# Scattering expert outputs by token, so that the last stage of a routed feed-forward kernel reads contiguous pairs

## The edit

Rows in `rows_in` become 258 wide: the token's first expert and twice its number are carried along. From them and the tile's expert VectorE computes the row 2 x token + (0 or 1) of every result in a tile, and GpSimd scatters each tile with one indirect DMA into `by_token`. The last stage loads 16 contiguous pairs of 128 x 1024 on SyncE's queue. Residual loads are spread over the expert loop on SyncE, one for every two tiles; the bias of half the tiles is added before the residual is stored, of the other half in the loop. Output stores move to ScalarE's queue. The sigmoid is written over its input, b1 of seven experts is loaded at one point, and buffers are laid out anew.

```diff
-        def store_rows(j, p):
-            r = sp.value_load(tab_out[0:1, ds(j, 1)], min_val=0, max_val=(2 * MAX_TILES - 1) * P)
-            sp.wait_ge(S["e_out_made"], j + 1)
-            sp.dma_start(rows_gated[ds(r, P), :], e_out[:, p, :]).then_inc(e_stored[p], 16)
...
+        with sp.Fori(2, HALF) as i:
+            for p in range(2):
+                load_next(2 * i + p, p)
+            load_residual(i - 2)
...
+        for p in range(2):
+            sp.wait_ge(e_stored[p], counts[p])
+        for t in range(TILES):
+            if t == LAST // (TOP * H):
+                sp.wait_ge(S["e_a_done"], MAX_TILES)
+            if t >= NB:
+                sp.wait_ge(c_loaded[t % NB], 16 * (t // NB))
+            sp.dma_start(pair[:, t], by_token[TOP * t * P:TOP * (t + 1) * P, :].rearrange("(p k) h -> p k h", k=TOP))\
+              .then_inc(c_loaded[t % NB], 16)
...
+                load_b1(range(0, EXPERTS - 1))
+            if s == IMAGES + 1:
+                sp.wait_ge(scattered[(NX - 1) % NX], 64 * scatters(NX - 1))
+                load_b1(range(EXPERTS - 1, EXPERTS))
...
+        def c_store(t, b):
+            act.wait_ge(S["c_out"], t + 1)
+            act.dma_start(out[ds(t * P, P), :], result[:, b, :]).then_inc(c_stored[b], 16)
...
         def scatter(u):
+            nonlocal steps
+            pool.wait_ge(S["xn2_made"], u + 1)
+            pool.tensor_copy(xn2[u % NX][:, :, D + 1], cst[:, C_TOKEN + 2 * u:C_TOKEN + 2 * u + 2]).then_inc(S["pool_step"], 1)
...
-        pool.wait_ge(S["e_a_done"], freed)
-        pool.tensor_tensor(rstd[:, 0], neg_half[:, :], neg_half[:, :], ALU.add)
-        for t in range(TILES):
-            pool.dma_start(res_in[:, t * D:(t + 1) * D], resid[t * P:(t + 1) * P, :]).then_inc(S["c_res"], 16)
...
-            for k, rows in enumerate((top1, top2)):
-                pool.indirect_dma_start(
-                    rows[:, t * H:(t + 1) * H], None, rows_gated[0:MAX_TILES * P, :],
-                    bass.IndirectOffsetOnAxis(ap=gated_i[:, t, k:k + 1], axis=0)).then_inc(c_loaded[k][t % NB], 16)
+        for j in range(MAX_TILES):
+            pool.wait_ge(S["e_row_made"], j + 1)
+            pool.wait_ge(S["e_out_made"], j + 1)
+            pool.indirect_dma_start(
+                by_token, bass.IndirectOffsetOnAxis(ap=e_row[:, j:j + 1], axis=0),
+                e_out[:, j % 2, :], None).then_inc(e_stored[j % 2], 16)
...
         def e_low(j, p):
             dve.wait_ge(S["e_hi"], j + 1)
+            at = ds(j, 1)
+            dve.scalar_tensor_tensor(e_row[:, at], e_in[:, p, D:D + 1], tile_e[:, at], e_in[:, p, D + 1:D + 2],
+                                     ALU.not_equal, ALU.add).then_inc(S["e_row_made"], 1)
...
-            dve.tensor_tensor(e_out[:, p], e_a[:, p], e_sig[:, p], ALU.mult).then_inc(S["e_out_made"], 1)
+            dve.tensor_tensor(e_out[:, p], e_a[:, p], e_b[:, p], ALU.mult).then_inc(S["e_out_made"], 1)
```

More of the change, by code:

```diff
@@ L41 @@
 REGION = IMAGES * SIZE + P
+ROW = D + 2
 MAX_TILES = (IMAGES * SIZE * TOP + EXPERTS * (P - 1)) // P
@@ L51 @@
 C_HALO = C_TILE + MAX_TILES
-C_UP = C_HALO + 2
+C_TOKEN = C_HALO + 2
+C_UP = C_TOKEN + TILES
 C_DOWN, C_BEFORE = C_UP + P, C_UP + 2 * P
@@ L72, in shape_constants, with pad_rows, build, _build @@
     c[9:18, C_HALO + 1] = 1.0
+    c[:, C_TOKEN:C_TOKEN + TILES] = TOP * (np.arange(TILES) * P + r[:, None])
     return c
-def build(nc, x, scharr, wqT, wkT, wvT, bq, bk, bv, wgT, w1T, b1, woT, bo, consts, zeros, out):
+PADS = EXPERTS + MAX_TILES - LEAST_TILES
+def pad_rows():
+    import numpy as np
+    rows = np.zeros((PADS * P, ROW), np.float32)
+    rows[:, D] = -1.0
+    rows[:, D + 1] = TOP * (TILES * P + np.arange(PADS * P))
+    return rows
+def build(nc, x, scharr, wqT, wkT, wvT, bq, bk, bv, wgT, w1T, b1, woT, bo, consts, pads, out):
     ctx = ExitStack()
     with ctx:
-        _build(nc, ctx, x, scharr, wqT, wkT, wvT, bq, bk, bv, wgT, w1T, b1, woT, bo, consts, zeros, out)
-def _build(nc, ctx, x, scharr, wqT, wkT, wvT, bq, bk, bv, wgT, w1T, b1, woT, bo, consts, zeros, out):
+        _build(nc, ctx, x, scharr, wqT, wkT, wvT, bq, bk, bv, wgT, w1T, b1, woT, bo, consts, pads, out)
+def _build(nc, ctx, x, scharr, wqT, wkT, wvT, bq, bk, bv, wgT, w1T, b1, woT, bo, consts, pads, out):
     ds = bass.ds
@@ L112, in _build @@
     NB = 4
-    w1_hi, res_in, top1 = overlaid(
-        EXPERTS * WE, [("w1_hi", EXPERTS * WE, F32R)], [("res_in", TILES * D, F32), ("top1", TILES * H, F32)])
-    w1_lo, w1_raw_all, top2, result_all, weighed_all = overlaid(
+    w1_hi, pair_all = overlaid(
+        EXPERTS * WE, [("w1_hi", EXPERTS * WE, F32R)], [("pair", TILES * TOP * H, F32)])
+    w1_lo, w1_raw_all, result_all, weighed_all = overlaid(
         EXPERTS * WE, [("w1_lo", EXPERTS * WE, F32R)], [("w1_raw", EXPERTS * WE, F32)],
-        [("top2", TILES * H, F32), ("result", NB * D, F32), ("weighed", NB * H, F32)])
-    RES_EXPERTS = -(-TILES * D // WE)
-    assert TILES * (H + D) <= LAST and TILES * H + NB * (H + D) <= LAST
+        [("result", NB * D, F32), ("weighed", NB * H, F32)])
+    pair = pair_all[:, :].rearrange("p (t k h) -> p t k h", t=TILES, k=TOP)
     result = result_all[:, :].rearrange("p (b d) -> p b d", b=NB)
     weighed = weighed_all[:, :].rearrange("p (b h) -> p b h", b=NB)
-    front_w, _ = overlaid(
-        6 * 2 * P + 2 * 2 * KD * D, [("front_w", 6 * 2 * P + 2 * 2 * KD * D, F32R)],
-        [("below", 2 * KH * D + 2 * H, F32R)])
+    front_w, soft, wo_all, e_in_all, e_b_all, e_a_all, _, wo_raw_all, _, sum_0 = overlaid(
+        2 * KH * D + 2 * ROW + 4 * H, [("front_w", 6 * 2 * P + 2 * 2 * KD * D, F32R), ("soft", 3 * 2 * P + 88, F32)],
+        [("wo_h", 2 * KH * D, F32R), ("e_in", 2 * ROW, F32), ("e_b", 2 * H, F32), ("e_a", 2 * H, F32)],
+        [("wo_below", KH * D, F32), ("wo_raw", KH * D, F32), ("below", 2 * ROW, F32), ("sum_0", 2 * H, F32R)])
     band = front_w[:, 0:12 * P].rearrange("p (g q o) -> p g q o", g=2, q=6)
     wqk = front_w[:, 12 * P:].rearrange("p (w g k e) -> p w g k e", w=2, g=2, k=KD)
-    wo_h = front_w[:, 0:2 * KH * D].rearrange("p (g k e) -> p g k e", g=2, k=KH)
+    wo_h = wo_all[:, :].rearrange("p (g k e) -> p g k e", g=2, k=KH)
     NW = 6
@@ L145, in _build @@
     halo_w = halo_all[:, 2 * SIZE:2 * SIZE + 2 * P].rearrange("p (k o) -> p k o", k=2)
-    work = sb("work", [P, 5888])
+    work = sb("work", [P, 5232])
     h_all = work[:, 0:2048].rearrange("p (b t w) -> p b t w", b=4, t=2)
[L148 to L156, removed]
+    xn2 = [a.rearrange("p (t w) -> p t w", t=2) for a in (work[:, 2048:2048 + 2 * ROW], work[:, 2564:2564 + 2 * ROW], xn2_2[:, :])]
+    xn2T = work[:, 3080:3592].rearrange("p (k n) -> p k n", k=KD)
@@ L157, in _build @@
+    qT = work[:, 3592:4104].rearrange("p (k n) -> p k n", k=KD)
+    kT = work[:, 4104:4616].rearrange("p (k n) -> p k n", k=KD)
+    v_sb = work[:, 4616:5128].rearrange("p (t w) -> p t w", t=2)
+    masked, probs, probsT = (soft[:, n * 2 * P:(n + 1) * 2 * P].rearrange("p (t w) -> p t w", t=2) for n in range(3))
     band_raw = work[:, 2048:2048 + 6 * P].rearrange("p (q o) -> p q o", q=6)
     early = work[:, 2816:2816 + 3 * P]
-    stage_qkv = work[:, 3584:3584 + 3 * KD * D].rearrange("p (w k e) -> p w k e", w=3, k=KD)
@@ L160, in _build @@
[L160 to L168, removed]
+    stage_qkv = work[:, 3592:3592 + 3 * KD * D].rearrange("p (w k e) -> p w k e", w=3, k=KD)
@@ new lines, in _build @@
+    htap = soft[0:HALO, 0:24].rearrange("p (n f) -> p n f", f=6)
+    taps = soft[:, 24:42]
+    res_in = work[:, 0:TILES * D]
+    wo_raw = wo_raw_all[:, :].rearrange("p (k e) -> p k e", k=KH)
+    e_out = work[:, 4096:4096 + 2 * H].rearrange("p (b h) -> p b h", b=2)
+    tile_e = work[:, 5128:5128 + MAX_TILES]
+    e_row = work[:, 5168:5168 + MAX_TILES].bitcast(I32)
+    e_in = e_in_all[:, :].rearrange("p (b d) -> p b d", b=2)
+    e_b = e_b_all[:, :].rearrange("p (b h) -> p b h", b=2)
+    e_a = e_a_all[:, :].rearrange("p (b h) -> p b h", b=2)
@@ L183, in _build @@
     htap_r = sb("htap_r", [HALO, 6], F32R)
-    stats = sb("stats", [P, 2, 2, 6])
+    stats = soft[:, 800:824].rearrange("p (n t w) -> p n t w", n=2, t=2)
     mv = sb("mv", [P, 2, 2, 2])
@@ L214, in _build @@
     ends = sb("ends", [P, EXPERTS])
[L215 to L218, removed]
+    passed, passed_n = (work[:, 3080 + n * 512:3080 + n * 512 + MAX_TILES * EXPERTS].rearrange("p (j e) -> p j e", e=EXPERTS)
                         for n in range(2))
-    expert_of, start_of, tiles_in, rows_before, need = (work[0:1, 4096 + n * 40:4096 + n * 40 + MAX_TILES] for n in range(5))
+    start_of, tiles_in, rows_before, need = (work[0:1, 4104 + n * 40:4104 + n * 40 + MAX_TILES] for n in range(4))
     tab_row = sb("tab_row", [1, MAX_TILES], I32)
@@ L224, in _build @@
     tab_pad = sb("tab_pad", [1, 3], I32)
[L225 to L230, removed]
+    of_later = work[0:1, 5207:5210]
+    real_i, real_at = (work[0:1, 5210 + n * 2:5212 + n * 2].bitcast(I32) for n in range(2))
```

(144 more changed lines are left out.)

72 lines of the change are left out of this document (18 added, 54 removed).

## The computation

```python
edges = conv2d(gray(x), scharr); h = abs(edges).sum(1) / 2      # token rows of 256
h = h + attention16(layernorm(h))                               # blocks of 16 rows
y = layernorm(h)
topk_val, topk_idx = top_k(softmax(y @ Wg.T), 2)
topk_val = topk_val / (topk_val.sum(-1) + 1e-9)
comb = (one_hot(topk_idx, 8) * topk_val[..., None]).sum(-2)
for e in range(8):
    a, b = split(y @ W1[e].T + b1[e])                           # 512 each
    eo = (a * sigmoid(b)) @ Wo.T + bo
    out = out + eo * comb[..., e:e+1]
return h + out
```

## Where the time went without the edit

| | us |
|---|---|
| median of 3 runs (324.6 to 325.07) | 324.68 |
| the profiled execution's own time | 326.9 |
| its span in the profile | 325.1 |
| PE busy | 269.8 (83%) |
| DVE busy | 230.7 (71%) |
| POOL busy | 145.4 (45%) |
| ACT busy | 131.4 (40%) |
| mean granted TensorE clock | 0.926 |

### Its profile

The page is one execution under the profiler, slowest core; times in us unless marked ns, Lnnn a source line. Parts: engine busy times, 40 slices in busy tenths (PEclk is TensorE's granted clock), DMA queues, the critical chain, the costliest instruction groups (busy, mean ns, idle before and its releaser), DMA issues.

```text
span 325.1 us, 6688 instructions
## 1 busy us (share of the span) xinstructions
PE 269.8 (83%) x1507; PEld 228.3 (70%) x1508; DVE 230.7 (71%) x635; ACT 131.4 (40%) x271; POOL 145.4 (45%) x216
## 2 busy tenths in 40 slices
PE   0448999998999987420699999999999999598886
PEld 0326988987989976320488887888888887487775
DVE  5944476887778576565168887888888788577885
ACT  1333567655575474330232332333233234444441
POOL 0008469598788688879000280000000004777750
PEclk9995999999999999655599999999999999789999
DMA  6575385375552851998223396334534433978882
GB/s 206 165 290 192 104 273 146 117 250 171 191 163 83 278 195 48 297 281 329 65 97 127 135 287 219 136 129 145 178 134 141 144 114 111 280 226 255 249 263 74
DMA packets 34322, 59.23 MB, mean 182 GB/s; under 512 B 5134, under 2 KB 22302, under 8 KB 33950
## 3 DMA queue, kind: packets, MB, share of 16 engines
q1 hardware_dynamic: 27792, 43.38, 40.2%
q0 software_dynamic: 4864, 14.69, 14.7%
q10 hardware_dynamic: 1646, 0.94, 1.0%
HBM read 40.22 MB, written 22.41 MB: 193 GB/s over the span
## 4 chain that ended last, share of the span: by engine, by line
PE 51%; POOL 17%; DMA 13%; issue 7%; DVE 6%; SPq 3%; ACT 1%; POOLq 0%; DVEq 0%; ACTq 0%
PE bank L1240 30%; PE both L1100 7%; POOL rows_in L650 6%; POOL top L699 6%; DMA top<-rows_gated,gated_i 5%; PE bank L1109 4%; POOL w_lo L622 3%; PE both L1225 3%; DMA work<-rows_in 3%; SPq L361 2%; PE bank L1198 2%; DMA rows_in<-work,place_i 2%; POOL rstd L637 1%; DMA w_raw<-w1T 1%; DMA work<-consts 1%
## 5 line engine op out<-in xcount | busy, mean ns | idle before, releaser
L1240 PE MATMUL bank<-w_hi,xT 128*128 x312 | 107.2, 408 | 0.8 <-DVE xT L1003 0.8
L1240 PEld LDWEIGHTS bank<-w_hi,xT 128*128 128x128 f32 x312 | 59.7, 191 | 13.3 <-issue 1.4
L1240 PE MATMUL bank<-w_lo,xT 128*128 x156 | 61.9, 397 | 0.0
L567 ACT ACTIVATE work<-work 128x512 f32<-128x512 f32 x39 | 24.6, 632 | 82.2 <-DVE work L1011 82.2
L1100 PE MATMUL both<-gray_r,front_w 128*128 128x512 f32 x144 | 42.7, 447 | 16.0 <-DVE gray_r L759 16.0
L622 POOL TENSOR_TENSOR w_lo<-w_raw,w_hi 128x256 fp32r<-128x256 f32 x64 | 48.9, 795 | 0.0
L1100 PEld LDWEIGHTS both<-gray_r,front_w 128*128 128x128 f32 x144 | 29.5, 214 | 22.3 <-issue 12.3
L699 POOL DMA_INDIRECT top<-rows_gated,gated_i x32 | 32.4, 1013 | 9.6 <-issue 8.2
L1013 DVE TENSOR_TENSOR work<-bank,b_all 128x512 f32<-128x512 f32 x39 | 27.0, 692 | 13.4 <-PE bank L1240 11.9
L692 POOL TENSOR_TENSOR vare<-neg_half 128x2 f32<-128x2 f32 x2 | 0.9, 428 | 77.8 <-DMA rows_gated<-work 77.8
L1011 DVE TENSOR_TENSOR work<-bank,b_all 128x512 f32<-128x512 f32 x39 | 27.0, 691 | 9.6 <-issue 6.0
(11 more groups left out here) (151 smaller groups left out, 470.8 us busy)
## 6 DMA issues: line engine op xcount, KB each, us to landing
rows_gated<-work SPq DMA_DIRECT2D x39, 256.0 KB, 2.0
w_raw<-w1T SPq DMA_DIRECT2D x16, 512.0 KB, 4.2
shared<-x SPq DMA_DIRECT2D x8, 768.0 KB, 6.6
work<-rows_in SPq DMA_DIRECT2D x38, 128.0 KB, 2.0
b_all<-b SPq DMA_DIRECT2D x8, 512.0 KB, 7.3
resid<-work SPq DMA_DIRECT2D x8, 256.0 KB, 4.5
res_in<-resid POOLq DMA_DIRECT2D x16, 128.0 KB, 3.9
out<-result SPq DMA_DIRECT2D x16, 128.0 KB, 3.3
```

Of the source, the lines that this page charges most:

```text
L567: act.activation(e_sig[:, p], e_b[:, p], ACT.Sigmoid).then_inc(S["e_sig_made"], 1)
L1240: last = pe.matmul(ps[:, :], xT_e[:, p, g, k, :], (w1_hi, w1_lo)[f][:, ds(off + k * 2 * H + col, H)], start=(n == 0), stop=(n == 3 * KD - 1))
```

## A guess before measuring

From about 157 us on, TensorE bounds the expert loop, then what feeds it bounds the last stage. Terms: 5.6 - 2.4 + 3.3 + 9.6 - 1 = 15 us gained, so 309.5 us, range 303 to 318.

## On the chip

Slower: a run takes 0.94% more time than it did.

The changed kernel takes 328.77 us (median of 4 runs, 326.8 to 329.01) against 324.64 us before (4 runs). The ratio is 1.0094, with a 95% interval from 1.0055 to 1.0132: slower by about 1%, where 309.5 us had been forecast. The profiled execution before was one of its longer ones (326.9 us, span 325.1), so the two spans, 325.1 and 326.7 us, lie closer together than the medians.

The account below looks back on a forecast made before the run.

Parts of the forecast that it names:

- strongest counter-case: Expert loop: two e_out buffers, indirect writes taking 7 us, each tile about 0.9 us longer, about 342 us; slower given 0.09.
- The earlier first tile: Start of the last stage: a contiguous load with its start and first weighing takes about 6 of 9.3 us; 3.3 us gained.
- Bias and token work: VectorE's new operation per expert tile, GpSimd's token copies and bias work: about 1 us lost.
- The residual burst: Expert loop at 191 us: 16 residual loads collide with an expert tile, a 5.82 us wait; removing them gains 5.6 us.
- The last stage's gain: Last stage: 16 tiles at 2.1 us instead of 2.7, from contiguous loads without GpSimd; 9.6 us gained.
- The later landing of the last tile: End of the expert loop: the last tile's indirect write takes 4.4 us where the store took 2.04; 2.4 us lost.

## Looking back

### Why the prediction was wrong

**Main cause.** The change made the kernel 0.9% slower because it gave VectorE new work and a new wait at places where, in its program order, they stand ahead of what the path needs. With the bias additions of two images, the bias additions in the expert loop and the indirect writes of the three padding tiles taken out together, the kernel took 319.61 us, 0.9823 of the kernel before, against 1.0094 with them: 8.8 us. By the traces 6.7 us of these lie where the three were taken out; the other 2.1 come from a shorter stretch at TensorE's low clock near 30 us, before any of the three acts. Counted from behind that stretch, the execution without the three is 6.0 us shorter than the kernel before and the one with them 0.7 us longer. That kernel leaves out needed bias, so the 6.7 us are a price, not a gain to be had by leaving something out.

**Padding at the head of the last stage: 3.3 us of waiting, not in the sum.** The forecast let the last stage begin when the first pair of rows has landed. It did land in time; ScalarE weighed it at 284.28 us. But VectorE, which has to add the two rows, was at a padding tile's gate product, whose buffer was held by the indirect write of another padding tile, which took 7.22 us against the pair loads at 400 GB/s. The addition came at 288.87 us, and TensorE had no work for 5.63 us. Its granted clock fell to 0.50, and the first product took 2.93 us, later ones 1.66; the kernel before started this stage at the low clock too (2.91 us). With only the padding writes left out the kernel took 323.67 us, 0.995 of the kernel before: 4.7 us less by the ratios, 3.3 of them seen in the trace, where the stretch from the last real tile's gate product to the first weighing fell from 13.47 to 10.19 us. The forecast's own strongest counter-case, that two output buffers are too few for an indirect write, was right in kind and wrong in place: in the loop the writes landed in 3.2 us in the median and no engine instruction waited for one. It bit once, behind the last real tile. The Trainium skill says, on the page "PSUM — Partial Sum Buffer", section "Engine vs sequencer instructions", that VectorE's queue is strictly first in, first out. The trace agrees: the addition, its data ready, stood some 4 us behind the padding.

**The earlier first tile did not come.** The forecast counted 3.3 us back because a contiguous load lands sooner than the gathers. But behind the last real tile come three tiles of padding, and the work on them fills about 10 us in both kernels: even with the three delays out, the first weighing came 9.98 us behind the last real gate product (10.19 before), right behind the last padding tile's product. The landing was not what ended last there.

**Bias and token work priced at 1 us: by the traces the bias alone cost 1.4 us in the first stage and 1.2 us in the loop** (2.8 and 1.8 by the ratios, the second hardly clear of noise). The step that failed summed small operations without asking what stands behind each. In the first stage the additions come right ahead of the masked scores of the last image (130.39 us in place of 128.49), and the product behind them met the lower clock, 2.08 us for 1.13. From a sum ahead of the additions to the first expert tile it took 37.72 us with them, 36.35 without, 35.59 before the change. In the loop VectorE had little room: four operations of 0.69, 0.69, 0.69 and 0.42 us are 2.49 of 2.97 us a tile, the new row computation adds 0.21, and every second tile 0.48 more; periods of 3.43 and 3.31 us followed. With the loop's additions left out they were gone, and the loop took 114.61 us for 115.79. Which wait makes TensorE late there is inferred from the order of the operations; the trace names none.

**The residual burst was priced at 5.6 us and was worth about nothing.** A transfer's time from start to landing, 5.82 us in the chain of waits, was taken for a stall of the engine that uses the data. The load had been started two tiles ahead. TensorE's tile periods there, 3.43 and 3.20 us for 2.97, say what it cost: 0.7 us. Spreading these loads in the kernel before, and nothing else, took both long periods away and gave 1.0019 of its time, with an interval from 0.9997 to 1.0041: the 0.7 us are too small to show in it.

**The last stage's gain was nearly right, in part by luck.** The forecast was 9.6 us gained over 16 tiles at 2.1 us in place of 2.7. The tiles came at 1.85 us, and from the first weighing to the end 7.5 us were gained, 8.4 without the three delays; the start at the low clock is part of both. Two things behind the 2.1 us were off. The bound from loads was taken at 331 GB/s, and the loads came at 416 (288 to 296 us). And the 1.99 us between tiles before held a bias addition of 0.48 us on VectorE, which like TensorE had no gap there (3.96 of 3.96 us busy). The change takes that addition out of this stage, so the gain there and the price of the bias elsewhere belong together; how much of the gain it makes was not isolated. The later landing of the last tile (2.4 us lost) and the earlier first tile (3.3 us gained) were to net 0.9; without the delays they netted 0.2 us.

**The bill**, by the profiled executions, which both have the long early stretch at the low clock: forecast -15.1 us, measured +1.6. Of the 16.7 us between, 5.7 are the three delays (6.7, less the 1 us that had been allowed for small work); 5.6 the burst that cost next to nothing; 1.4 a loop that still runs slower per tile without the delays (114.35 us from the first transposes to the last real gate product, 112.96 before); 1.2 the last stage's gain, 8.4 for 9.6; 0.7 its start, 0.2 for 0.9; 2.1 the rest of the first stage. By the medians the loss is larger, +3.1 us (0.94% of 324.64).

**Open.** Even without the bias additions the expert loop takes 3.02 us a tile against 2.97, with TensorE busy throughout, and the first stage keeps 2.1 us that the additions don't explain. What makes them so was not isolated. DMA traffic beside the loop is no good candidate for the 3.02 us: in the kernel before with spread residual loads the period was 2.99 us at 176 GB/s (200 to 230 us; 171 in the changed kernel), and 2.99 as well before these loads started and after they had ended. The indirect writes and the new row computation, which run in every real tile, were not taken out and remain as rivals.

### What to carry to other kernels

Before pricing a new small operation, look at what stands behind it in the engine's program order at that place; ahead of work that the path needs, an addition costs what the engine would not have waited anyway (here 1.4 us for 2.77 us of additions). A long transfer on the chain of waits is a stall only if the consumer stood idle for it, which its own period shows. Work for padding stays on the path if it shares buffers or an engine's order with the real work behind it, so follow the last real tile through the padding to the first instruction of the next stage. And before a gain between two profiles is credited to an edit, compare them at a point ahead of it: here 2.1 of 8.8 us were there already.

### What the hardware showed unexpectedly

Two VectorE additions of 128x256 with two inputs from SBUF took 1.89 us while GpSimd's subtraction ran, and 0.88 us elsewhere, as here in the timeline of the changed kernel:

```profile
141.56 0.88 DVE L879 SCALAR_TENSOR_TENSOR work<-bo_all,wsum,work 128x256 f32<-128x256 f32 x2
```

GpSimd's four subtractions took 3.14 us beside them, against 2.78 before the change. Two more executions with the same additions show the same: 1.89 us beside 3.13 (without the padding writes) and beside 3.14 (without the loop's additions). The Trainium skill states on the page "SBUF — State Buffer", section "SBUF: two separate sides", that VectorE and GpSimd hold a port pair of SBUF as an exclusive lock, also when a VectorE operation has two SBUF inputs and GpSimd reads SBUF. The trace fits that: both engines took longer, and neither got through at its own pace.

The same indirect write of 256 KB took 3.2 us to land in the median of the loop and 7.22 us, from the start of its issue, when it started just behind the first of the contiguous 512 KB loads, up to four of which are in flight.
